# A decoder layer on one core: slots replaced by a written order of steps for each engine

### Which function is being tuned?

```python
def attn(x):                       # x: layernormed, 8 heads of 16
    Q, K, V = x@Wq + bq, x@Wk + bk, x@Wv + bv
    qq, kq = Q@Wc2q + bc2q, K@Wc2q + bc2q           # 8 numbers a head
    fid = qq.kq / (|qq| |kq|)                       # cosine, 128 x 128 a head
    qw = fid * (1 + 0.1*sin(pi*fid))
    probs = softmax(0.5*qw + 0.5*Q.K/4)
    x1 = layernorm(x + (probs@V)@Wo + bo)*g1 + beta1
    qm = (x1@W1 + b1)@Wm + bm                       # 8 numbers a token
    qe = tanh(qm)*cos(qm*pi/4)
    return layernorm(x1 + (qe@Wqo + bqo)@W2 + b2)*g2 + beta2
x = x + attn(layernorm(x))
l = layernorm(x) @ ctx.T / sqrt(128)
x = x + softmax(where(mask < -1, mask, l)) @ ctx
t = layernorm(x)                   # 1024 tokens, 16 experts, 80 slots each
e = argmax(t @ gate_w.T); w = softmax(t @ gate_w.T)[e]
x = x + (w * gelu(t @ w1[e]) @ w2[e]  if the rank in the expert < 80 else 0)
```

### What does the change do?

- The slots, the table `AT` and the common list of roots are gone. Each engine has its steps as functions and an order of calls written out by hand; each root counts on a semaphore of its own.
- The K=1 products with `biasY` and `biasA` are gone, and so are the two products that made these rows: `bo` is added to the kept input, `bv` to the attention output, in copies of ScalarE. The term that the extra column of `RA` carried into the square sum is added by GpSimd (`ve`). In the prologue the bias of the small queries and keys now enters by two K=1 products, ScalarE squares straight from PSUM, and the order of loads, constants and products is another.
- The context is turned and centred between the groups of the cosine loop, in banks 6 and 7, and no longer in slots 0 to 3.
- Token rows in the DRAM table are 258 numbers long instead of 130: they carry the residual row too, which is added to the product of the second expert layer, and the last indirect DMA writes without accumulating.
- The filler products ahead of the experts are 34 of bf16 with 512 columns instead of 22 of f32 with 128.

The diff, cut:

```diff
-ROW = D + 2
+ROW = 2 * D + 2
...
-        AT = [[(k - HG * pair - 6, pair) for pair in range(NPAIR) if 0 <= k - HG * pair - 6 < NSTAGES] for k in range(NSLOTS)]
...
# SyncE: tokens back, then their residual rows
             sp.wait_ge(s["sent"], 16 * B)
-            sp.wait_ge(s["o_ps"], NPAIR)
+            sp.wait_ge(s["u_ps"], NPAIR)
             for e in range(0, NE, 4):
-                sp.dma_start(xd[:, e:e + 4, :],
-                             toks[e * CAP:(e + 4) * CAP, :].rearrange("(e c) r -> c e r", e=4)).then_inc(s[f"back{e // 4}"], 16)
+                sp.dma_start(xd[:, e:e + 4, 0:D + 2],
+                             toks[e * CAP:(e + 4) * CAP, 0:D + 2].rearrange("(e c) r -> c e r", e=4)).then_inc(s[f"back{e // 4}"], 16)
+            for h, back in enumerate(("back_res0", "back_res1")):
+                es = slice(h * NE // 2, (h + 1) * NE // 2)
+                sp.dma_start(xd[:, es, D + 2:ROW],
+                             toks[es.start * CAP:es.stop * CAP, D + 2:ROW].rearrange("(e c) r -> c e r", c=CAP)).then_inc(s[back], 16)
...
# GpSimd
+            def rstd_1(p):
+                pb = batches(p)
+                pool.wait_ge(s["s1_sb"], PAIR * (p + 1))
+                link(g.tensor_scalar(ve[:, 1, pb], acc[:, 0, pb], D * LN_EPS, 1.0, ALU.add, ALU.mult))
+                g.tensor_tensor(rstd[:, 1, pb], ve[:, 1, pb], mhalf[:, 0:PAIR], ALU.pow).then_inc(s["rstd1"], 1)
+                g.tensor_scalar(ve[:, 5, pb], ve[:, 1, pb], LN_EPS, 1.0, ALU.mult, ALU.mult)
...
+            rstd_1(0); cosine_of(0); rstd_1(1); rstd_2(0); cosine_of(1); rstd_3(0); rstd_1(2); rstd_2(1); cosine_of(2); rstd_3(1)
+            rstd_4(0); rstd_2(2); rstd_1(3); scaled_tanh(3); rstd_3(2); rstd_2(3); rstd_3(3); scatter(0); rstd_4(1); scatter(1)
+            rstd_4(2); rstd_4(3); scatter(2); scatter(3)
...
                 g.indirect_dma_start(rows, bass.IndirectOffsetOnAxis(ap=xd[:, e, D + 1:D + 2].bitcast(U32), axis=0),
-                                     eo[:, e, :], None, bounds_check=TOK - 1, oob_is_err=False,
-                                     compute_op=ALU.add).then_inc(s["routed"], 16)
+                                     eo[:, e, :], None, bounds_check=TOK - 1, oob_is_err=False).then_inc(s["routed"], 16)
...
# VectorE
-                v.tensor_tensor(qk[:, hb, :], quads(4 + h), bqkr.unsqueeze(1).broadcast_to([128, HALF, 128]),
-                                ALU.add).then_inc(s["qk_sb"], 1)
-                dve.wait_ge(s["qk_sb"], h + 1)
-                last = v.tensor_tensor(sq[:, hb, :], qk[:, hb, :], qk[:, hb, :], ALU.mult)
+                dve.wait_ge(s["sq_sb"], h + 1)
+                last = v.tensor_reduce(t0[:, hb, :], sq[:, hb, :].rearrange("p b (n q) -> p b n q", q=NQ), X, ALU.add)
...
-                v.tensor_scalar(eo[:, e, :], ps[EO_BANK[e % 3]][0:CAP, 0:128], xd[:, e, D:D + 1], None,
-                                ALU.mult).then_inc(s["eo_sb"], 1)
+                v.scalar_tensor_tensor(eo[:, e, :], ps[EO_BANK[e % 3]][0:CAP, 0:128], xd[:, e, D:D + 1], xd[:, e, D + 2:ROW],
+                                       ALU.mult, ALU.add).then_inc(s["eo_sb"], 1)
...
# ScalarE
-                    a.activation(atT, ps[U_BANK][:, 0:256], ACT.Copy).then_inc(s["atT_sb"], 1)
+                a.activation(atT, ps[U_BANK][:, 0:256], ACT.Identity, bias=gob[:, 2:3]).then_inc(s["atT_sb"], 1)
+            def add_bo(h):
+                hb = slice(h * HALF, (h + 1) * HALF)
+                a.activation(tT[:, hb, :], tT[:, hb, :], ACT.Identity, bias=gob[:, 1:2]).then_inc(s["tT_bo"], 1)
...
# TensorE
             cosines(2)
             turn_maxima(0)
+            turn_ctx(0)
+            maxima(4)
+            maxima(5)
+            centre_ctx(0)
+            cosines(3)
+            turn_ctx(1)
+            maxima(6)
+            centre_ctx(1)
+            maxima(7)
...
-                    t.matmul(ps[Y_BANK][:, 0:PAIR * RIN], ones1[:], biasY.rearrange("p b c -> p (b c)"),
-                             start=True, stop=False, skip_group_check=True)
-                    t.matmul(ps[PAIR_BANK[p]][:, 0:PAIR * RA], ones1[:], biasA.rearrange("p b c -> p (b c)"),
-                             start=True, stop=False, skip_group_check=True)
...
+            dots(0); turn_maxima(1); maxima(8); dots(2); mix(0, 0); dots(4); maxima(9); mix(0, 1); dots(6); turn_back(0)
+            maxima(10); project_input(0); turn_att(0); maxima(11); project(0); mix(1, 0); turn_maxima(2); mix(1, 1); dots(8)
+            turn_back(1); maxima(12); dots(10); turn_att(1); maxima(13); turn_qe(0); mix(2, 0); project_input(1); maxima(14)
+            project(1); feed(0); maxima(15); mix(2, 1); turn_maxima(3); turn_back(2); dots(12); turn_x2(0); turn_att(2); dots(14)
+            mix(3, 0); turn_qe(1); logits(0); project_input(2); mix(3, 1); project(2); feed(1); turn_back(3); turn_weights(0)
+            weigh(0); turn_x2(1); turn_att(3); turn_x3(0); gate(0); logits(1); turn_qe(2); rank(0); feed(2); project_input(3)
+            project(3); turn_weights(1); turn_x2(2); weigh(1); turn_x3(1); logits(2); turn_qe(3); gate(1); feed(3)
+            turn_weights(2); weigh(2); turn_x2(3); turn_x3(2); rank(1); logits(3); gate(2); turn_weights(3); weigh(3); rank(2)
+            turn_x3(3); gate(3); rank(3)
...
-            keep_warm(7, 22)
+            for _ in range(34):
+                t.matmul(ps[7][:], onesb[:], kTb[:, 0, 0:HALF, :].rearrange("p b s -> p (b s)"), start=True, stop=True)
```

More of the change, by code:

```diff
@@ L424, in _ @@
[L424 to L433, removed]
@@ L505, in _ @@
             for h in range(NHALF):
+                act.wait_ge(s["qk_ps"], h + 1)
+                a.activation(sq[:, h * HALF:(h + 1) * HALF, :], quads(4 + h), ACT.Square).then_inc(s["sq_sb"], 1)
+            for h in range(NHALF):
                 hb = slice(h * HALF, (h + 1) * HALF)
@@ new lines, in qe_copy, with x2_copy, logits_scaled @@
+            def qe_copy(p):
+                act.wait_ge(s["qeT_ps"], p + 1)
+                if p >= 2:
+                    act.wait_ge(s["ff_ps"], p - 1)
+                a.activation(qeT[0:NQ + 1, p % 2, :], ps[Y_BANK][0:NQ + 1, 0:PAIR * 128], ACT.Copy).then_inc(s["qeT_sb"], 1)
+            def x2_copy(p):
+                act.wait_ge(s["x2T_ps"], p + 1)
+                a.activation(tT[:, batches(p), :], turned(p), ACT.Copy).then_inc(s["x2T_sb"], 1)
+            def logits_scaled(p):
+                act.wait_ge(s["lg_ps"], p + 1)
+                act.wait_ge(s["rstd3"], p + 1)
+                for n, b in enumerate(of_pair(p)):
+                    last = a.activation(lg_[:, b, :], product(p)[:, n, :], ACT.Copy, scale=rstd[:, 3, b:b + 1])
+                last.then_inc(s["lg_raw"], 1)
@@ new lines, in logits_exp, with weights_copy, x3_copy @@
+            def logits_exp(p):
+                act.wait_ge(s["lg_sb"], p + 1)
+                for b in of_pair(p):
+                    last = a.activation(lg_[:, b, :], lg_[:, b, :], ACT.Exp, bias=ngm[:, b:b + 1], accum_out=sume[:, b:b + 1])
+                last.then_inc(s["ex_sb"], 1)
+            def weights_copy(p):
+                act.wait_ge(s["pT_ps"], p + 1)
+                a.activation(pT[:, batches(p), :], turned(p), ACT.Copy).then_inc(s["pT_sb"], 1)
+            def x3_copy(p):
+                act.wait_ge(s["x3T_ps"], p + 1)
+                a.activation(tT[:, batches(p), :], turned(p), ACT.Copy).then_inc(s["x3T_sb"], 1)
@@ new lines, in residual_copy, with gate_exp @@
+            def residual_copy(p):
+                act.wait_ge(s["x3_sb"], p + 1)
+                if p == 0:
+                    act.wait_ge(s["c_pay"], 1)
+                a.activation(pay[:, batches(p), D + 2:ROW], xs[:, batches(p), :], ACT.Copy).then_inc(s["pay_res"], 1)
+            def gate_exp(p):
+                act.wait_ge(s["rx_sb"], p + 1)
+                for b in of_pair(p):
+                    last = a.activation(rt[:, 1, b, :], rt[:, 2, b, :], ACT.Exp, bias=r1[:, 5, b:b + 1],
+                                        scale=rstd[:, 4, b:b + 1], accum_out=r1[:, 1, b:b + 1])
+                last.then_inc(s["re_sb"], 1)
@@ L678, in link, with stats @@
                 after(mark(ins))
[L680 to L684 removed]
+            def stats(i, src, bs):
+                sums = [mark(v.bn_stats(bns[:, b, :], src[:, b, :])) for b in bs]
                 for n, b in enumerate(bs):
@@ L769, in _ @@
                 gain(k)
-            for k in range(HG):
-                maximum(k)
+            maximum(0)
+            maximum(1)
             dve.wait_ge(s["fold_ps"], 4)
+            dve.wait_ge(s["least_ps"], 1)
             dve.wait_ge(s["l_b2"], 32)
@@ L782, in _ @@
             v.tensor_scalar(small[:], least2[:, 2:3], COS_EPS, None, ALU.is_lt).then_inc(s["small_known"], 1)
-            for k in range(HG, GROUPS):
+            for k in range(HG, 2 * HG):
                 gain(k)
-            for k in range(HG, 2 * HG):
-                maximum(k)
+            maximum(2)
+            maximum(3)
```

(153 more changed lines are left out.)

796 lines of the change are left out of this document (309 added, 487 removed).

### What does the profiler show before the change?

How to read it: one execution, slowest core, us unless ns; L and a number is a source line. 1 busy time by engine, 2 the same in 40 slices (tenths; PEclk the granted TensorE clock), 3 DMA queues, 4 the chain that set the end, 5 groups by cost and what they waited for, 6 DMA issues and landing times.

```text
span 224.3 us, 2888 instructions
## 1 busy us (share of the span) xinstructions
PE 161.3 (72%) x990; PEld 125.0 (56%) x990; DVE 96.1 (43%) x304; ACT 69.1 (31%) x193; POOL 80.9 (36%) x166
## 2 busy tenths in 40 slices
PE   0679279889698989859917952984344949999920
PEld 0476168556344446537716742773233949999920
DVE  2799951787644052424053362538465200121210
ACT  2114234727313231522343242134240313232300
POOL 4745910061000000442252327630615300478882
PEclk9999956955555555785785596566555695999995
DMA  6518999980000000000000000100101050022221
GB/s 107 139 27 245 333 338 339 335 217 3 6 0 0 3 0 0 3 0 0 0 0 14 12 0 0 49 0 4 47 0 41 11 124 0 7 17 21 16 17 11
DMA packets 18517, 13.94 MB, mean 62 GB/s; under 512 B 6085, under 2 KB 14022, under 8 KB 18500
## 3 DMA queue, kind: packets, MB, share of 16 engines
q1 hardware_dynamic: 16132, 12.79, 20.1%
q0 software_dynamic: 1792, 0.90, 3.3%
q10 hardware_dynamic: 576, 0.04, 0.2%
HBM read 11.63 MB, written 2.38 MB: 62 GB/s over the span
## 4 chain that ended last, share of the span: by engine, by line
PE 55%; DVE 18%; POOL 11%; issue 6%; DMA 4%; ACT 3%; SPq 1%; DVEq 0%; POOLq 0%
PE bank L1340 6%; PE bank L1326 6%; PE bank L1159 5%; PE bank L1065 4%; PE bank L969 3%; PE bank L1174 2%; PE bank L1216 2%; DMA xs<-in_x 2%; POOL out L473 2%; PE bank L1301 2%; PE bank L1211 2%; PE bank L1221 2%; PE bank L1193 2%; DVE G L735 2%; PE bank L1154 2%
## 5 line engine op out<-in xcount | busy, mean ns | idle before, releaser
L473 POOL DMA_INDIRECT out<-md,G x16 | 22.6, 1410 | 18.9 <-DVE md L958 15.8
L373 POOL TENSOR_TENSOR rstd<-md,mhalf 128x2 f32<-128x2 f32 x8 | 5.6, 700 | 53.6 <-ACT md L574 53.6
L1340 PE MATMUL bank<-w2s,G 128*80 128x128 f32 x128 | 23.8, 278 | 0.0
L1326 PE MATMUL bank<-G,w1s 128*128 128x80 f32 x128 | 23.4, 282 | 0.0
L1326 PEld LDWEIGHTS bank<-G,w1s 128*128 128x128 f32 x128 | 21.0, 215 | 0.0
L958 DVE TENSOR_SCALAR md<-bank,G 80x128 f32<-80x128 f32 x16 | 5.5, 346 | 33.6 <-PE bank L1340 33.6
L765 DVE TENSOR_REDUCE md<-bank 128x4 f32<-128x512 f32 x16 | 10.6, 688 | 19.1 <-PE bank L1087 19.0
L1340 PEld LDWEIGHTS bank<-w2s,G 128*80 128x80 f32 x128 | 14.6, 155 | 0.0
L638 ACT ACTIVATE G<-G 128x512 f32<-128x512 f32 x16 | 10.0, 624 | 13.0 <-DVE G L820 13.0
L463 POOL DMA_INDIRECT slot_tokens<-md,si x8 | 8.3, 1038 | 15.4 <-DVE si L941 13.4
L1159 PE MATMUL bank<-md,kT 32*128 32x256 f32 x64 | 13.6, 565 | 0.0
(11 more groups left out here) (268 smaller groups left out, 358.0 us busy)
## 6 DMA issues: line engine op xcount, KB each, us to landing
w1s<-in_L_ffn_w SPq DMA_DIRECT2D x4, 1024.0 KB, 12.3
slot_tokens<-blank SPq DMA_DIRECT2D x1, 650.0 KB, 11.2
G<-slot_tokens SPq DMA_DIRECT2D x4, 162.5 KB, 3.2
xs<-in_x SPq DMA_DIRECT2D x2, 256.0 KB, 3.8
G<-in_L_attn_W SPq DMA_DIRECT2D x2, 256.0 KB
cx<-in_ctx SPq DMA_DIRECT2D x1, 512.0 KB, 4.2
mk<-in_mask_BxSxS_fk SPq DMA_DIRECT2D x1, 512.0 KB, 5.5
out<-xs SPq DMA_DIRECT2D x4, 128.0 KB, 2.0
```

The costliest lines, as they stand in the source:

```text
L473: g.indirect_dma_start(rows, bass.IndirectOffsetOnAxis(ap=xd[:, e, D + 1:D + 2].bitcast(U32), axis=0), eo[:, e, :], None, bounds_check=TOK ...
L1326: last = t.matmul(ps[5 + e % 3][:, c * CAP:(c + 1) * CAP], w1s[:, e, c * 128:(c + 1) * 128], xdT[:, e * CAP:(e + 1) * CAP], start=True, st ...
L1340: last = t.matmul(ps[EO_BANK[e % 3]][0:CAP, 0:128], hT[:, e % 3, c, :], w2s[:, e, c, :], start=(c == 0), stop=(c == 3))
```

### How long did it take before?

| | before |
|---|---|
| median of 3 runs | 228.94 us (224.54 to 229.0) |
| the profiled execution | 226.1 us, its span 224.3 us |
| mean granted clock of TensorE | 0.705 |
| PE busy | 161.3 us, 72% |
| PEld busy | 125.0 us, 56% |
| DVE busy | 96.1 us, 43% |
| ACT busy | 69.1 us, 31% |
| POOL busy | 80.9 us, 36% |

### What was expected?

It took TensorE to bound the attention loop and expert products, with short steps between and a GpSimd tail after. Terms 8.8 + 6 + 2 + 2 + 2.5 + 3.5 = 24.8 us, about 21 kept: from 228.9 to 208 us, range 198 to 217.

### Did it help?

Faster: a run takes 10.7% less time than it did.

The kernel after takes 201.66 us, median of 10 runs (198.7 to 208.02); in the same rounds the kernel before took 224.62 us (222.13 to 229.0). The ratio is 0.8927, with a 95% interval of 0.8874 to 0.898: faster by about 11%. The profiled execution of after took 201.27 us, its span is 199.5 us, the mean granted clock of TensorE 0.766 (0.705 before).

The account below looks back on a forecast made before the run.

Parts of the forecast that it names:

- the K=1 products: Attention loop: the bias products cost 4.6 and 4.2 us on a busy TensorE, so nearly all 8.8 us go.
- the cosine's wait: Attention loop: TensorE waits 10.9 us for GpSimd's cosine; the new order puts other work there, counted as 6 us.
- the context: Centring the context (4.1 us) moves into the cosine loop, where VectorE shares the bound: 2 us gained.
- the prologue: Start of the kernel: fewer VectorE passes before the norms, an estimate of 2 us gained, without a profile row.
- the allowance of 3.8 us: Whole kernel: 24.8 us cut to about 21 for longer payload rows, GpSimd steps at the first root and fixed-order stalls.
- The warm start of the experts: Expert products: first 5.4 us run at clock 0.50; longer wide fillers ahead should give full speed, about 2.5 us gained.
- The tail: After the last product, 9.7 us: plain indirect DMAs (1038 against 1410 ns) shrink GpSimd's backlog, 3.5 us off the end.
- The doubled length of the token rows: Token payload: rows double in length, one reason for keeping about 21 us of 24.8; no size of its own.

### Why was the prediction right, and where its sum was not?

The prediction was 208 us with a range of 198 to 217; measured were 201.66 us. The direction and the range hold. Of the 6.3 us between forecast and measurement 4.3 lie in the starting point: the prediction started from 228.9 us, the median of three runs, and the kernel before had 224.62 in the rounds with the kernel after. The gain was put at 21 us and measured at 23.0.

That gain is a sum of terms that missed in opposite directions, and here luck helped. Up to the last rank product, where the loop and its later stages end, the prediction had 18.8 us (8.8 for the K=1 products, 6 for the cosine's wait, 2 for the context, 2 for the prologue); the profiles have 32.7. Behind it they have 9.8 us lost on the way to the experts, for which only the allowance of 3.8 us stood, and 1.4 lost in the expert products, where 2.5 were to be gained. That the sum before the allowance, 24.8 us, equals the difference of the two profiled spans (224.3 and 199.5) is chance.

The main cause of the gain is the written order of steps: with the steps of all four engines put back into slot order (and the matching plan of banks), and all else as in the kernel after, the kernel took 218.84 us, 0.9709 of the kernel before against 0.8927. From the first scores to the last rank product (the attention loop with its later stages, up to the product that gives the last tokens their slots) that is 105.9 us against 81.1. Each engine's program waits at a step until its input is there, and the steps behind it wait too: in slot order TensorE idled 36.0 us in this stretch, in the written order 16.1. Its granted clock was higher as well, 0.69 of full speed against 0.60, and the same products kept it busy for 65.0 us instead of 69.9. Of the kernel's 23.0 us the order alone is 17.2 by these medians (14.0 of 24.8 by the spans of the profiles); how much of it the plan of banks makes was not tried.

**The wait for the cosine, put at 6 us.** The prediction took one wait of TensorE, 10.9 us for GpSimd's cosine, and had most of it filled. That wait fell to 3.8 us, by 7.1, so the term was good for what it named. What failed is that it stood for the whole order. The slot order also held TensorE back at the exponentials of the masked softmax (8.6 us in slot order, 1.4 in the written one). This is the mis-sized term: 6 us against 24.8 in the stretch. Of these, 9.1 were given back on the way to the experts and 3.7 in the expert products, as follows.

**What the order costs behind the last rank product, not in the prediction except in its allowance of 3.8 us.** From there to the first expert product it was 11.7 us before and is 21.6 after; in slot order with all else as after it was 12.5. The trace shows why. Before, and in slot order, six of the eight indirect DMAs of the token table were out when the last rank product ran. After, two are out. The other six run between 144.3 and 155.2 us, since GpSimd stands 9.0 us at the gate weight of the second pair, which VectorE makes only behind the slots of the last pair (start, length, and the idle time before it with what ended it; the last rank product starts at 141.3):

```profile
144.26 1.03 POOL L455 DMA_INDIRECT slot_tokens<-md,si  x1 [9.01 <-DVE md L949]
...
150.31 1.03 POOL L455 DMA_INDIRECT slot_tokens<-md,si  x1 [1.63 <-DVE md L949]
...
154.20 0.97 POOL L455 DMA_INDIRECT slot_tokens<-md,si  x1 [0.30 <-issue]
```

That the order of these steps on VectorE is what costs the 9.8 us was read from the trace and not tried.

**The K=1 products, put at 8.8 us.** The products are gone from the loop. Put back with a row of zeros they were busy for 7.4 us, and the kernel's median rose by 6.9. The stretch grew by 9.6 us, partly because its clock was 0.63 instead of 0.69 in that profile. The mechanism was right; the size for the kernel is uncertain, as the intervals overlap. The change also puts two K=1 products of 512 columns into the prologue, where they are busy for 4.0 us; the prediction did not count them.

**The context in the cosine loop, put at 2 us, and the prologue, put at 2 us.** Together they did not bring the first scores forward: these start 2.0 us later than before. The cosine loop starts at 26.5 us instead of 38.8, but that is no gain of 12 us, for small products of the prologue now run behind its start: the profile counts 90 entries of TensorE ahead of it instead of 118, and 129 instead of 89 in it, of which only 12 are the context's. With the context alone put back behind the first scores, those start at 54.1 us, 4.2 sooner than before, and this is what prologue and loop gained together, by one profile. The loop took 27.1 us without the context and 33.9 with it. So it had no room for the 6.3 us of turns and centring, and the 2 us are not there: the whole kernel was 203.05 us with the context put back, its shortest execution 196.47 against 198.7, no loss that can be told. One reason of the quicker prologue is that GpSimd now waits until VectorE's inverse norms are done. Those took 9.1 us before and 3.7 after, and 6.1 when GpSimd was let in again.

**The warm start of the experts, put at 2.5 us.** It did not happen; the products take 30.1 us instead of 28.7. The prediction held a longer stretch of fillers to be enough and did not ask where it ends. The 34 fillers end 7.5 us before the first tokens, and the first products run at a granted clock of 0.50. With 70 fillers the gap was 1.4 us, followed by thinly spaced turns, and the clock still was at 0.50 for 8.7 us. With 84, up to the last tokens, it stayed at 1.00, and the products took 26.3 us. So the gain is there to be had in this stage, 2.4 us against before where 2.5 were put; the whole kernel had 199.69 us then, which is not clear of 201.66.

**The tail, put at 3.5 us.** It went from 9.7 to 6.4 us, 3.3 less. The plain indirect DMA takes 912 ns of GpSimd instead of 1410. With the accumulating one put back (and GpSimd let in beside the norms in the same kernel) the tail was 9.3 us.

The doubled length of the token rows did not show as a term of its own: the four transfers of the tokens back land in 3.5 us, before in 3.2. The two that bring the residual rows take 6.1 us, beside the turns and the first products.

### What carries over to other kernels?

An engine that takes its steps in order pays at every step whose input is late, and a rule that places all stages at a fixed distance makes these waits the same in each round: list the engine's waits, and move steps that are ready ahead of each. Then look at what the new order puts last, since the final chain (here the gate weights and, behind them, six indirect DMAs that put tokens into the table) is not hidden by anything. Filler work here kept the clock where it reached to the dense work, and mostly lost it where a gap and thinly spaced turns lay between; read where it ends, not how much there is. And compare stage by stage: a forecast of the total can hold while its terms miss both ways.

### What did the runs show of the hardware?

- VectorE's operations on two SBUF inputs of 128 x 128 f32 took 0.29 us alone and mostly 0.66 us while GpSimd worked; one took 2.31 us before, beside a GpSimd addition over 128 x 1024 that took 2.37 us. The Trainium skill, "GPSIMD Engine Reference", section Specifications, says that GpSimd's SBUF interfaces are shared with VectorE, with contention for instructions of two SBUF inputs or in a two-port mode. The trace agrees, and the run with the overlap back does too (0.66 us again). An operation with one input in PSUM and one in SBUF was not touched there: four of 128 x 256 took 1.42 us beside GpSimd's work and, in after, 1.42 us alone.
- TensorE's granted clock fell from 1.00 to 0.50 across 1.4 us of idling and 3.2 us of turns that kept it 75% busy (2.39 of 3.20 us). Through the gap and the first turns it was still 1.00; it came back after 8.7 us of dense products. In slot order it stayed at 1.00 across 2.50 us in which TensorE was busy for 1.31.
- A product of a single row (K=1) is not cheap: eight with 274 or 258 columns of f32 kept TensorE busy for 7.4 us, 0.93 us each; in the same run the eight with 128 rows and 136 columns took 4.7 us, 0.59 each. Per column that is 3.5 against 4.3 ns.
- TensorE stood 2.7 us before and 4.0 us after between the cosine loop and the first scores, where the code has a conditional block that is not entered, with nothing that the profile names as the releaser. Why it varies stays open.
